# Another order and other queues for loading and preparing the weights of a graph-layer kernel

**Trace summary.** One profiled execution on the slowest core, in us unless ns is written; L12 is line 12 of the kernel. 1 busy time (PEld: TensorE's weight loads), 2 busy tenths in 40 slices (PEclk: granted clock), 3 DMA queues, 4 the chain that ended last, 5 costly groups with the idle time before them and its releaser, 6 DMA issues.

```text
span 450.9 us, 9648 instructions
## 1 busy us (share of the span) xinstructions
PE 414.7 (92%) x3092; PEld 395.4 (88%) x3092; DVE 406.5 (90%) x1072; ACT 329.8 (73%) x709; POOL 375.3 (83%) x718
## 2 busy tenths in 40 slices
PE   0689999999999999999999999999999999999741
PEld 0578999999999999999999999999999999999731
DVE  0688999999999999999999999999999999999751
ACT  2455777778877888778877888778877788776642
POOL 2647878998999989999999989999999989986543
PEclk9999999999999999999999999999999999999985
DMA  7922222323222233333222233333222432100002
GB/s 199 237 32 60 60 60 58 84 60 74 65 54 62 77 82 82 82 82 82 54 52 64 74 82 82 82 82 81 53 55 58 104 84 58 38 25 24 25 23 70
DMA packets 62872, 32.23 MB, mean 71 GB/s; under 512 B 36480, under 2 KB 62208, under 8 KB 62848
## 3 DMA queue, kind: packets, MB, share of 16 engines
q1 hardware_dynamic: 62848, 31.93, 28.5%
HBM read 19.33 MB, written 8.39 MB: 61 GB/s over the span
## 4 chain that ended last, share of the span: by engine, by line
PE 86%; DVE 2%; POOL 1%; ACT 1%; issue 0%; ACTq 0%; POOLq 0%
PE ps L663 80%; PE ps L741 3%; PE ps L748 3%; DVE y L519 0%; DVE xdlo L620 0%; DVE bn_y L534 0%; POOL rs_o L357 0%; POOL res L350 0%; ACT x L462 0%; ACT xdhi L391 0%; DVE a_pre L599 0%; DVE hw L607 0%; DVE zlo L512 0%; DVE vlo L548 0%; POOL rs_y L318 0%
## 5 line engine op out<-in xcount | busy, mean ns | idle before, releaser
L342 POOL TENSOR_TENSOR hwlo<-hw,hwhi 128x512 fp32r<-128x512 f32 x32 | 47.7, 1491 | 15.2 <-ACT hwhi L396 15.2
L350 POOL TENSOR_TENSOR res<-x,th 128x512 f32<-128x512 f32 x32 | 41.6, 1299 | 8.2 <-ACT th L404 8.2
L462 ACT ACTIVATE x<-y,nb_y,rs_y 128x256 f32<-128x256 f32 x64 | 35.0, 594 | 15.4 <-POOL nb_y L320 15.2
L346 POOL TENSOR_TENSOR xlo<-x_t,xhi 128x512 fp32r<-128x512 f32 x32 | 42.6, 1331 | 0.0
L663 PE MATMUL ps<-Ghi,vhi 128*128 128x256 f32 x256 | 40.6, 281 | 1.6 <-DVE vlo L548 1.6
L663 PE MATMUL ps<-HBhi,HT 128*128 128x258 f32 x128 | 26.5, 289 | 15.7 <-POOL HBlo L310 12.4
L663 PE MATMUL ps<-Glo,vhi 128*128 128x256 f32 x256 | 40.8, 282 | 0.0
L663 PE MATMUL ps<-Ghi,vlo 128*128 128x256 f32 x256 | 40.8, 282 | 0.0
L663 PE MATMUL ps<-W1hi,uhi 128*128 128x512 f32 x128 | 40.0, 393 | 0.0
L663 PE MATMUL ps<-W1lo,uhi 128*128 128x512 f32 x128 | 39.9, 393 | 0.0
L663 PE MATMUL ps<-W1hi,ulo 128*128 128x512 f32 x128 | 39.7, 392 | 0.0
(11 more groups left out here) (117 smaller groups left out, 1560.8 us busy)
## 6 DMA issues: line engine op xcount, KB each, us to landing
adj_t<-in_adj_dram SPq DMA_DIRECT2D x32, 256.0 KB, 2.8
x_t<-in_x_dram SPq DMA_DIRECT2D x32, 256.0 KB, 3.0
out_dram<-out_t SPq DMA_DIRECT2D x32, 256.0 KB, 2.3
wd_t<-in_adj_dram SPq DMA_DIRECT2D x64, 1.0 KB, 2.4
z<-in_L_gnn_W_dram SPq DMA_DIRECT2D x2, 512.0 KB, 5.5
HTb<-Hb SPq DMA_TRANSPOSE x32, 3.1
b_b<-in_L_gnn_b_dram SPq DMA_DIRECT2D x2, 256.0 KB, 5.7
x<-in_L_gnn_gamma_dram SPq DMA_DIRECT2D x1, 256.0 KB, 6.0
```

The lines of the kernel that those rows point to most:

```text
L342: nc.gpsimd.tensor_tensor(hwlo[:, j2], hw[:, j2], hwhi[:, j2].bitcast(F32), ALU.subtract).then_inc(g_w, 1)
L346: nc.gpsimd.tensor_tensor(xlo[:, j2], x_t[:, j], xhi[:, j2].bitcast(F32), ALU.subtract).then_inc(g_x, 1)
L350: nc.gpsimd.tensor_tensor(res[:, j2], x1[:, j], th[:, j2], ALU.add).then_inc(g_res, 1)
L462: last = nc.scalar.activation(x1[:, j, c], y[:, j2, c], ACT.Identity, bias=nb_y[:, j2, c:c + 1], scale=rs_y[:, j2, c:c + 1])
```

**Timings so far.**

| | before |
|---|---|
| median of 3 executions | 455.36 us (453.69 to 456.43) |
| the profiled execution: time, span | 452.71 us, 450.9 us |
| TensorE busy | 414.7 us (92%) |
| VectorE busy | 406.5 us (90%) |
| GpSimd busy | 375.3 us (83%) |
| ScalarE busy | 329.8 us (73%) |
| TensorE's share of the chain that ended last | 86% |
| data moved | 32.23 MB, 71 GB/s over the span |

**Task.**

```python
# layer 0 (hypergraph convolution, twice), y + x
H  = (adj != 0);  w = adj[first row]
Dn = 1 / (H @ w);  Be = 1 / H.sum(axis=1)          # 0 where the sum is 0
conv(x, W, b) = Dn * (H @ (Be * (H.T @ (x @ W.T)))) + b
h = relu(conv(x, W1, b1));  h = layer_norm(h) * gamma + beta
x1 = layernorm(x + conv(h, W2, b2) + x)
# layer 1
A = max(adj != 0, eye);  dinv = rsqrt(A.sum(-1))
out = layernorm(x1 + tanh(dinv * A * dinv @ x1 @ W + b))
```

**Patch.**

- SyncE's queue no longer loads any weight or vector. ScalarE's queue loads gamma, beta, b1, b2 and b as rows of one partition each, then W1, W2 and W.
- TensorE spreads the four rows over 128 partitions by products of a row of ones and the row, into PSUM. Gamma and beta are read there; b1, b2 and b are copied to SBUF by ScalarE ahead of its first slot.
- Ahead of the row products TensorE multiplies the identity with itself 14 times. The W1 transposes follow the row products, ahead of the first S; W1hi and W1lo are made one slot earlier.
- VectorE's gamma and beta products move behind ulo, directly ahead of the centring of G.
- In the unrolled slots SyncE's transposing DMA goes ahead of the loads of the next graph.

```diff
 # sync
-                once(t, -2, load_w1_w2)      # W1, W2, gamma, beta (the vectors to 128 partitions each)
-                once(t, -1, load_rest)       # b1, b2, b, W
+                if isinstance(t, int) and live(t, 3):
+                    g, j2 = t + 3, (k + 1) % 2
+                    sp.wait_ge(v_h, g + 1)
+                    if live(g, -2):
+                        sp.wait_ge(a_ht, g - 1)
+                    turn_h(g, j2)
                 if live(t, 4):
                     ...
-                    elif live(g, -4):
-                        sp.wait_ge(v_h, g - 3)
                     load_adj(g, j)
                 ...
-                if live(t, 3):
-                    g, j2 = t + 3, (k + 1) % 2
-                    if isinstance(t, int):
-                        sp.wait_ge(v_h, g + 1)
-                        if live(g, -2):
-                            sp.wait_ge(a_ht, g - 1)
-                    turn_h(g, j2)
+                if not isinstance(t, int):
+                    turn_h(t + 3, (k + 1) % 2)
 # scalar
+            def load_weights():
+                for q, vec in enumerate((gamma, beta, b1)):
+                    nc.scalar.dma_start(rows[:, q], vec.rearrange("(o h) -> o h", o=1)).then_inc(s_rows, 16)
+                for q, vec in enumerate((b2, b)):
+                    nc.scalar.dma_start(rows[:, 3, q * D:(q + 1) * D],
+                                        vec.rearrange("(o d) -> o d", o=1)).then_inc(s_rows, 16)
+                nc.scalar.dma_start(W1n, W1.rearrange("(t p) d -> p t d", p=P)).then_inc(s_w1, 16)
+                nc.scalar.dma_start(W2n, W2.rearrange("(t p) d -> p t d", p=P)).then_inc(s_w2, 16)
+                nc.scalar.dma_start(Wn[:], W.rearrange("(t p) d -> p t d", p=P)).then_inc(s_wb, 16)
+
+            def copy_bias_rows():
+                act.wait_ge(r_ps, 4)
+                nc.scalar.copy(b1_b[:], ps[:, ROW_BANK[2]]).then_inc(b_rows, 1)
+                nc.scalar.copy(b2L_b[:].rearrange("p t d -> p (t d)"), ps[:, ROW_BANK[3]]).then_inc(b_rows, 1)
 ...
-                once(t, -2, w1_high)         # ahead of HBhi
                 if live(t, 3):
                     ...                      # HBhi
+                once(t, -3, w1_high)
 ...
+            load_weights()
+            copy_bias_rows()
             run_slots(act, slot)
 # vector
-                once(t, -1, gamma_beta_products)   # ahead of Hb
 ...
-                once(t, -1, w1_low)
                 if live(t, 1):
                     ...                            # ulo
+                once(t, -1, gamma_beta_products)
                 once(t, -1, centre_g)
+                once(t, -2, w1_low)
 # tensor
+            def warm_up():
+                for _ in range(14):
+                    nc.tensor.matmul(ps[:, W_WARM, 0:P], ident[:], ident[:], start=True, stop=True)
+
+            def spread_rows():
+                pe.wait_ge(s_rows, 5 * 16)
+                for q in range(4):
+                    nc.tensor.matmul(ps[:, ROW_BANK[q]], ones_row[:], rows[:, q], start=True, stop=True).then_inc(r_ps, 1)
 ...
                 once(t, -1, wait_constants)
+                once(t, -1, warm_up)
+                once(t, -1, spread_rows)
+                once(t, -1, transpose_w1)
 ...
-                once(t, 0, transpose_w1)
+                once(t, 0, wait_bias_rows)
```

More of the change, by code:

```diff
@@ L104, in bass_resnorm_graph_layers @@
         b1_b = sb("b1_b", [P, DH])
-        b2_b = sb("b2_b", [P, CT, D])
-        bL_b = sb("bL_b", [P, D])
+        b2L_b = sb("b2L_b", [P, 2, D])
+        rows = sb("rows", [1, 4, DH])
+        ones_row = sb("ones_row", [1, P])
         bW_b = sb("bW_b", [P, D])
@@ L153, in bass_resnorm_graph_layers @@
         Gn, Bn = (buf[:].rearrange("p b t d -> p b (t d)") for buf in (th, out_t))
-        gamma_b, beta_b = (x1[:, q].rearrange("p t d -> p (t d)") for q in range(2))
+        b2_2, bL_b = b2L_b[:, 0:1].to_broadcast([P, CT, D]), b2L_b[:, 1]
         b_sq = res[:, 0].rearrange("p t d -> p (t d)")[:, 0:2 * P].rearrange("p (o m) -> p o m", m=P)
@@ L160, in bass_resnorm_graph_layers @@
         Y_BANK, A_BANK, W_BANK = 5, 4, 7
-        G_BANK, B_BANK = (4, 5), 6
-        s_w1, s_w2, s_wb = sem("w1_in"), sem("w2_gamma_beta_in"), sem("w_and_biases_in")
+        G_BANK, B_BANK, ROW_BANK, W_WARM = (4, 5), 6, (6, 7, 0, 1), 4
+        gamma_b, beta_b = (ps[:, ROW_BANK[q]] for q in range(2))
+        s_w1, s_w2, s_wb, s_rows = sem("w1_in"), sem("w2_in"), sem("w_in"), sem("rows_in")
+        r_ps, b_rows = sem("rows_spread"), sem("bias_rows_copied")
         s_adj = [sem(f"adj_in{j}") for j in range(4)]
@@ L227, in diag_of @@
                 return bass.AP(tensor=flat.tensor, offset=flat.offset, ap=[[C + 1, P], [(C + 1) * P, CT]])
[L229 to L243, removed]
             def turn_h(g, j2):
@@ L286, in _ @@
             nc.gpsimd.memset(ident[:], 0.0).then_inc(s_id0, 1)
+            nc.gpsimd.memset(ones_row[:], 1.0).then_inc(s_id, 1)
             nc.gpsimd.memset(half_pow[:, 0:2], -1.0).then_inc(s_id, 1)
@@ L298, in _ @@
                                     pattern=[[-1, P]], channel_multiplier=1).then_inc(s_id, 1)
-            pool.wait_ge(s_id, 9)
+            pool.wait_ge(s_id, 10)
             def slot(t, k):
@@ L377, in g_w_high @@
             def g_w_high():
-                act.wait_ge(s_wb, 4 * 16)
+                act.wait_ge(s_wb, 16)
                 nc.scalar.copy(Whi[:], Wn[:]).then_inc(ww_hi, 1)
@@ L470, in gamma_beta_products @@
             def gamma_beta_products():
-                dve.wait_ge(s_w2, 3 * 16)
+                dve.wait_ge(s_w2, 16)
+                dve.wait_ge(r_ps, 2)
                 for m, vec, total in ((Gn, gamma_b, g_sum), (Bn, beta_b, b_sum)):
@@ L479, in wait_biases @@
             def wait_biases():
-                dve.wait_ge(s_wb, 4 * 16)
+                dve.wait_ge(b_rows, 2)
             def w1_low():
@@ L494, in centre_g @@
                     nc.vector.tensor_scalar(Gn[:, o], Gn[:, o], g_mean[:, o:o + 1], None, ALU.subtract).then_inc(g_c, 1)
-                dve.wait_ge(s_id, 9)
+                dve.wait_ge(s_id, 10)
                 for o in range(DT):
@@ L562, in slot @@
                     g, j, j2 = t, k, k % 2
-                    nc.vector.scalar_tensor_tensor(xb[:, j2], x_t[:, j], 2.0, b2_b[:], ALU.mult, ALU.add).then_inc(v_xb, 1)
-                once(t, -1, gamma_beta_products)
+                    nc.vector.scalar_tensor_tensor(xb[:, j2], x_t[:, j], 2.0, b2_2, ALU.mult, ALU.add).then_inc(v_xb, 1)
                 if live(t, 3):
@@ L599, in slot @@
                         last = nc.vector.scalar_tensor_tensor(a_pre[:, j2, c], ps[:, A_BANK, c * D:(c + 1) * D],
-                                                              sc[:, j, 2 + c:3 + c], bL_b[:], ALU.mult, ALU.add)
+                                                              sc[:, j, 2 + c:3 + c], bL_b, ALU.mult, ALU.add)
                     last.then_inc(v_a, 1)
@@ L671, in wait_constants @@
             def wait_constants():
-                pe.wait_ge(s_id, 9)
+                pe.wait_ge(s_id, 10)
+            def warm_up():
[5 more added lines that the diff above has]
+                    nc.tensor.matmul(ps[:, ROW_BANK[q]], ones_row[:], rows[:, q], start=True, stop=True).then_inc(r_ps, 1)
             def transpose_w1():
@@ L693, in transpose_g, with wait_bias_rows @@
                 last.then_inc(b_ps, 1)
+            def wait_bias_rows():
+                pe.wait_ge(b_rows, 2)
             def wait_w1():
```

**Forecast.** TensorE, hardly pausing from the first V transposes, was taken to bound the kernel. Centring 2.9 us later, part returned, put V about 2.0 us later, on a base the prediction does not state: 457.4 us, range 454.0 to 460.0.

**Outcome.** The kernel now needs 0.69% more time.

The kernel became slower: 457.76 us median of 20 executions (455.91 to 459.23) against 454.7 us (452.51 to 456.71) before, a ratio of 1.0069 (95% interval 1.0051 to 1.0087), or 3.1 us. The profiled executions differ by more, 456.2 against 450.9 us of span, since the traced one of before (452.71 us) was among its fastest and the traced one of after (458.01 us) is near its median. So the traces give places and order, the medians the size.

The account below looks back on a forecast made before the run.

Parts of the forecast that it names:

- The end moves with the first V transposes: From the V transposes at 27.85 us TensorE hardly pauses, so the end moves by what their start moves.
- The second H transpose gets earlier: At the start, loading and so the second H transpose get earlier; part of the gain on offer, then spent.
- ScalarE free at 11.9 us, first S at 15.8: Bias copies wait for identity (5 us) and row products (3.8 us): ScalarE free at 11.9, first S 15.8, not 12.42.
- The first products find a faster TensorE: At the first S, a gain on offer: the same pair took 0.77 us at 12.42 and 0.48 at 20.93.
- The second S near 21.5, 0.6 us late: Behind the first S, ScalarE takes Shi, then the second HT; the second S falls near 21.5, against 20.93.
- Centring 2.9 us later, at 24.5: On VectorE, gamma and beta products now stand behind ulo, ahead of centring: from 21.60 to about 24.5.
- 0.9 us of the delay is returned before the V transposes: Between centring and V, part of the 2.9 us is returned, so V starts about 2.0 us later.
- the two that were given: Reasons for the return: W1lo (1.2 us) left VectorE's path; the b_sum spread there need not meet a GpSimd operation.
- V 2.0 us later, 457.4 us: The V transposes start about 2.0 us later, and the whole kernel takes 457.4 us.
- within 0.5%: Whole kernel: the time stays within 0.5% of the kernel before, chance 0.43.
- slower: Whole kernel: the change makes it slower, chance 0.40.
- The strongest other way, early row products, a first S at 12.4 and 452.5 us: Row products 8 us early, first S at 12.4, second 3 us earlier, VectorE's 2.6 us hidden: 452.5 us; no chance given.

Follow-up runs that it names:

- all three places undone: The changed kernel without identity products, with bias copies behind the first HBhi and gamma and beta products back ahead of the third Hb: 454.25 us, ratio 1.0001.

**Why the time and the direction came out right, and which steps erred.**

The kernel became 3.1 us slower (457.76 against 454.7 us), for two reasons. ScalarE copied the bias rows ahead of all other work and so waited 6.81 us for TensorE's row products; with these copies behind the first HBhi the kernel took 455.89 us (ratio to the kernel before 1.0030 instead of 1.0069, 1.8 us back). And VectorE's gamma and beta products stood between ulo and the centring of G, where TensorE waits for them; put back, the kernel took 456.81 us (ratio 1.0040, 1.3 us back), and moved there alone in the kernel before they cost 1.1 us (ratio 1.0025, 1.0003 to 1.0046). With both undone it took 454.36 us, ratio 0.9984 (0.9963 to 1.0005).

- *The end moves with the first V transposes.* Right: they started 4.93 us later in the traces, the same transposes near 410 us 5.02 later, and TensorE is busy 40.00 of 40.00 us in between. In the traces of the six kernels that undo or move single parts, the two agree within 0.4 us as well. Only the last stages added to it in some: the executions profiled without the identity products, with the gamma products put back and with the copies moved lost another 1.2 to 1.6 us.
- *The second H transpose gets earlier.* Right, but not because the loading got earlier. The second adj arrived 4.3 us later (VectorE takes it at 10.83 instead of 6.54), and the transposing DMA was issued at 11.28 instead of 10.98. It landed after 2.4 us instead of 5.7, as few other transfers ran beside it: the DMA engines were busy 0.00 to 0.88 of each microsecond from 11 to 16 us, against 0.95 and more before. This is argued from these times and was not isolated.
- *ScalarE free at 11.9 us, first S at 15.8.* Right in mechanism, too small: the fourteen identity products were estimated at 5 us and took 6.14, the four row products at 3.8 and took 4.13, so ScalarE took HT at 13.04 and the first S started at 16.99 (before: 8.48 and 12.42).
- *The first products find a faster TensorE.* This step failed. The first S pair took 0.77 us, as before, and the first U products even ran slower than before (2.90 us instead of 1.67). The identity products did raise the clock, for the row products (weight loads 0.42 us apart against 0.85 without them), but it was granted at 0.50 again from about 11 us to 24, through the first S and U.
- *The second S near 21.5, 0.6 us late.* This term was mis-sized most: 23.68, 2.75 us late. Of the 2.2 us missed, 1.2 is the first S itself, and 1.0 the step from the first S to the second (6.69 us instead of the 5.7 counted). Most of the latter is the clock: Shi came 2.09 us after the first S had started, as before, against 1.23 us for the second S of the kernel before, at the full clock. The second HT came 2.87 us late, which is 4.57 less the 1.70 that the kernel before had lost waiting for its DMA.
- *Centring 2.9 us later, at 24.5.* The gamma products' 2.4 us moved onto the path, as was forecast, but centring came 5.81 us later, at 27.41, as ulo was 3.37 us late: it waits for uhi, and uhi waited for the slow U products, which hang on the first S and not on the second.
- *0.9 us of the delay is returned before the V transposes.* Right in size (5.81 at centring, 4.93 at V), but for another reason than the two that were given. The work of W1lo, which left VectorE's path, had not held up ulo before: VectorE still waited 0.45 us for uhi there. The b_sum spread did take 0.48 us instead of 1.51, but TensorE's b_sum products follow its G transposes without a wait in both kernels (24.22 and 29.27). What gave 0.82 us back is slack: before, TensorE came to the G transposes at 23.35, behind its R products, without waiting for centring; now it waits 1.62 us and starts them 4.99 us later.
- *V 2.0 us later, 457.4 us.* V was 4.93 us later between the two traces, the medians differ by 3.1. That the forecast lies 0.4 us from the median is luck in part: it added 2.0 us to 455.36, the median of three executions, and over twenty that median is 454.7; the delay itself was a third too small. The chances put "within 0.5%" (0.43) ahead of "slower" (0.40), and it came out 0.69% slower.
- *The strongest other way, early row products, a first S at 12.4 and 452.5 us.* It did not happen even with all three places undone (454.25 us): the row products then ended at 11.5 us, and the first S started at 13.74, as the transposing DMA landed later. That the weight loads beside it made it late was not isolated.

On the clock the Trainium skill, "TensorE: Matmul & The Clock Gate", section "Why this matters for your kernels", advises to keep TensorE continuously busy to reach the higher clock and to warm it up with matmuls. The trace agrees for the identity products and disagrees for the row products, which read a single partition: without the identity products TensorE was busy with these from 4.05 to 11.2 us, and the eight records of the W1 transposes right behind them still took 1.97 us, as at a granted clock of 0.50 in the change, against 1.09 us in the kernel with the gamma products put back, where the clock had not yet fallen. Here the measurement decides. What in these products keeps the clock low was not tried.

The Trainium skill, "FP8 and Floating Point Precision", section "TensorE Precision Notes", puts true f32 at four passes. The trace agrees: a row product of 512 f32 columns has two records 0.42 us apart at the fast clock, 0.84 us in all, against 0.23 us for 512 columns in fp32r (a pair of W1hi products every 0.46), a factor of 3.7.

**What to carry to other kernels.**

A preparation step costs nothing in an engine's pause, and behind the last input of the path its length less the slack that follows (2.4 us of products, 0.82 of slack here): look for the pause in that engine's timeline, and don't put an in-order engine's first instruction behind another engine's long queue. An earlier load is worth at most the wait that it ended (1.61 us here). Products that warm TensorE up far ahead of the path gave the path nothing here; whether they would directly ahead of it was not tried.

**What the runs showed of the hardware that was not expected.**

- The row products, of one partition each, did not raise TensorE's clock: 7.16 us of them without a gap all ran at 1.2 GHz. Nor did they hold it: in the kernel with the bias copies moved TensorE had been busy without a gap since 1.85 us, with the identity products and then with these, and the granted clock still fell to 0.50 between 9 and 10 us, in the midst of the row products.
- The granted clock of the profile's rows is not to be relied on near the start. Without the identity products it reads 1.00 throughout the first 26 us, with a first S pair of 0.77 us and pairs of 0.63 behind it, as in the change at 0.50, where the full clock gives 0.48 and 0.40. In the kernel before it reads 1.00 as well where the first S pair takes 0.77 us. The durations tell the level there.
- The 14 identity products (28 records) took 6.14, 4.88, 5.34 and 5.41 us in four traces: the moment at which the clock rises differs by over a microsecond between executions. With them, the row products ended at 12.0, 10.4, 12.1 and 12.1 us.
- It differs at the end of the kernel too. In the chain of waits of the kernel with the gamma products put back, 20 products near the end take 4.17 us; the kernel before did the same 20 in 1.21 and 1.71 us. Start us, us, what:

```profile
428.12 4.17 PE ps L667 x20
```

```profile
426.28 1.21 PE ps L663 x8
427.51 1.71 PE ps L663 x12
```

In that kernel the granted clock from 428 to 434 us is 0.72, in the kernel before 1.00 from 426 to 432. It is 0.72 there as well in the traces without the identity products and with the bias copies moved, and 1.00 in the changed kernel from 430 to 436. Nothing in the change reaches this stretch. Such a microsecond at either end is why single traces of these kernels differ by more or less than their medians.
